# One fill fewer on GpSimd: the layers' gathers without the idle memset ahead of each group of four

## The chip, the cores and the metric

The kernel runs on one core of one Trainium2 chip. The metric is the device time of one execution in microseconds; smaller is better. The time before is the median of three runs.

The engines are named as in the profile: PE is TensorE's matmul and PEld its weight load, DVE is VectorE, ACT is ScalarE, POOL is GpSimd, SP is SyncE. A trailing q (ACTq, SPq) means that engine's instruction queue, which issues DMAs and semaphore operations.

## The reference

A graph network of five layers over 6250 nodes and 106250 edges, and behind it a feed-forward block with routed experts. The part that matters here is the sum over edges in each layer:

```python
for l in range(N_LAYERS):                       # 5 layers, HIDDEN = 256
    edge_fea = concatenate([edge_attr[:, 3:] @ ew1[l], edge_attr[:, 0:3] @ ew2[l]], axis=-1)
    msg = norm[:, None] * (h[row] + edge_fea)   # one row of h for each edge
    agg = segment_sum(msg, col, num_segments=n) # summed by the target node
    h = relu(concatenate([h, agg], axis=1) @ mlp_w[l] + mlp_b[l])
    h = batchnorm(h)                            # relu behind it, but not in the last layer
x = x + h
x = x + ffn(layernorm(x))                       # a shared expert, and 2 of 8 routed ones
```

## The kernel before

Nodes are held in 49 tiles of 128. A layer's sums are made in two ways. For 21 of the tiles (the dense ones) a table of edge counts is kept in HBM, 128 x 49 x 128 cells a tile; it is loaded in four parts of 12 or 13 blocks (`load`, L1326, DMAs of ACT's queue at L1335), and PE multiplies each block with the rows of one node tile that lie in SBUF (`dense_sums`, L1925, matmuls at L1941 and L1942; in the first layer at L1937 to L1939). For the other 28 tiles, and for edges that the tables miss, the rows of the source nodes are gathered: a **group** is K = 4 indirect DMAs of 128 rows each, issued by POOL (L1249), and PE sums a group with eight matmuls against one-hot matrices (`chunk`, L1870 and L1871; in the first layer L1865 to L1867). A layer has 124 groups.

The order of the work is written out by hand and held by semaphores. Gathered rows go into a ring of R = 4 slots, one for each group. Around one group:

- ACT copies the group's four columns of source indices into `index` (`indices`, L1279) and counts `index_ready`. In the first layer it waits for `group_done` of the slot's last use, later for `landed`. Between groups the same queue issues the loads of the dense table, and each of these waits until PE has used the part that it replaces.
- POOL waits for `index_ready`, and in layers after the first also for `group_done` (PE has done with the slot), and issues the four gathers.
- DVE builds the one-hot matrices (L1493) and counts `hot_in`; SP waits for the four gathers (`gathered[r]`) and, after the first layer, for `hot_in`, and then counts `landed` (L1187).
- PE waits for `landed` (in the first layer for `hot_in`), does its eight matmuls and counts `group_done`.

PE's order within a layer interleaves the groups with the parts of the dense sums (`unit`, L1970): part, some groups, part, and so on. POOL's loop runs over steps of four groups (31 steps a layer), r = 0 to 3 within one.

`idle` (L267) is a tile of 128 x 960 floats that nothing reads. POOL fills it with zeros in two places: in `rest` (L443), called between the scatters that build the dense tables, one fill for each four scatters, and in the layers ahead of each group of gathers (L1242), where a wait on `rested` (the count of fills done so far) stands before it. The two places of the layers' loop are these:

```python
pool.wait_ge(rested, now * R + (r + rests[0]))          # L1240
pool.memset(idle[:], 0.0).then_inc(rested, 1)           # L1242
pool.wait_ge(index_ready, now * R + (r + 1))            # L1243
pool.wait_ge(group_done, now * R + (r + 1))             # L1246, not in the first layer
pool.indirect_dma_start(got[:, j, :], None, rows, ...)  # L1249, four times
```

Of the kernel before, what the change touches and what calls it, by code (L numbers as in the profile page):

```python
# [34 lines left out]
R = 4  # L35
# [10 lines left out]
def build(nc, x, src, dst, attr, mlp_w, mlp_b, ew1, ew2, bn_g, bn_b,  # L46
# [49 lines left out]
    with ExitStack() as ctx:  # L96
        def sb(name, shape, dt=F32):
            return ctx.enter_context(nc.sbuf_tensor(name, shape, dt))

        def sem(name):  # L100
            return ctx.enter_context(nc.semaphore(name))
# [165 lines left out]
        idle = sb("idle", [P, REST_W])  # L267
        rested = sem("rested")
        rests = [0]
# [131 lines left out]
        def gated(engine):  # L401
            engine.sem_inc(gate, 1)
# [47 lines left out]
        def scatter_round(pool, j):  # L450

            for i in range(ND):
                if (j * ND + i) % BURST == BURST - 1:
                    rest(pool)
                if i % QT == 0:
                    n = 16 * min(QT, ND - i)
                    if j == 0:
                        pool.wait_ge(dense_zero[i // QT], n)
                    else:
                        pool.wait_ge(scattered[i // QT], n * j)  # L460
                pool.indirect_dma_start(dense, bass.IndirectOffsetOnAxis(ap=scatter_at[:, i, j:j + 1], axis=0), times[:, i, j:j + 1], None,  # L461
                                        element_offset=i * ROOM).then_inc(scattered[i // QT], 16)
# [15 lines left out]
        with nc.Block() as block:  # L478
            @block.sync
            def _(sp):  # L480
                sp.wait_ge(padded, 2)
                for d, s in [*edge_parts(dst, dst_int, 1), *edge_parts(src, src_int, 1)]:
                    sp.dma_start(s, d).then_inc(edges_in, 16)
                sp.wait_ge(padded, 3)
                for d, s in edge_parts(attr, attr_in, A):
                    sp.dma_start(s, d).then_inc(attr_loaded, 16)
                sp.wait_ge(padded, 5)
                load_w2(sp, 0)
                load_w1(sp, 0)
                sp.wait_ge(zeros_ready, 2)  # L490
                sp.wait_ge(windows_in, 16 * 2 * ND)
                for i in range(ND):
                    sp.dma_start(dense[i * ROOM:i * ROOM + CELLS, :].rearrange("(p f) a -> p (f a)", p=P), zeros.bitcast(BF16))\
                        .then_inc(dense_zero[i // QT], 16)
                sp.wait_ge(edges_in, 16 * 6)
                sp.wait_ge(attr_loaded, 16 * 3)
                sp.wait_ge(w1_in, 16)
                sp.wait_ge(w2_in, 48)
                for part in range(2):
                    sp.wait_ge(x_in[part], 16 * len(list(x_runs(part))))  # L500
# [287 lines left out]
        def pair_width(p):  # L788
            return min(2, NT - p * 2)
# [355 lines left out]
        def placed(engine, kind, a, b, slot):  # L1145

            return nc.Fori(a, b, engines=bass.OrderedEngineSet([engine.engine]), head_slot={kind: slot})

        def in_layers(engine, body):

            body(0, True, False)
            with engine.Fori(1, L - 1) as l:
                body(l, False, False)
            body(L - 1, False, True)

        def counter(engine, name):

            r = engine.alloc_register(name)
            engine.reg_mov(r, 0)
            return r  # L1160
# [6 lines left out]
        with nc.Block() as block:  # L1167
# [56 lines left out]
            @block.gpsimd  # L1224
            def _(pool):
                for j in range(ROUNDS[1], ROUNDS[2]):
                    scatter_round(pool, j)
                quad = counter(pool, "pool_quad")
                steps_h = pool.value_load(plan_h[:, NG + ND:NG + ND + 1], min_val=1, max_val=NT * MAXG)

                def layer(l, first, final):
                    if not first:

                        pool.wait_ge(rows_stored, l * (16 * ROW_STORES))
                        pool.wait_ge(edge_turned, -(-NBLOCK // 4))
                        gated(pool)
                    with placed(pool, mybir.EngineType.Pool, 0, steps_h, 0):
                        now = pool.snap(quad, min_val=0, max_val=MAX_ALL)
                        for r in range(R):
                            pool.wait_ge(rested, now * R + (r + rests[0]))  # L1240
                            gated(pool)
                            pool.memset(idle[:], 0.0).then_inc(rested, 1)  # L1242
                            pool.wait_ge(index_ready, now * R + (r + 1))  # L1243
                            gated(pool)
                            if not first:
                                pool.wait_ge(group_done, now * R + (r + 1))  # L1246
                                gated(pool)
                            for j in range(r * K, r * K + K):
                                pool.indirect_dma_start(  # L1249
                                    got0_words[:, j, 0:W0 // 2] if first else got[:, j, :], None, rows0 if first else rows,  # L1250
                                    bass.IndirectOffsetOnAxis(ap=index[:, j:j + 1], axis=0)).then_inc(gathered[r], 16)
                        pool.reg_add(quad, quad, 1)
                    if final:
                        pool.wait_ge(sum_done, l * NT + (NT - 1))
                        pool.memset(resid[:, NT - 1, :], 0.0).then_inc(pad_zero, 1)
                        return
                    for p in range(NPAIR):
                        w = pair_width(p)
                        pool.wait_ge(row_taken, l * NPAIR + p + 5)
                        gated(pool)  # L1260
                        pool.tensor_copy(high_parts[:, p * 2:p * 2 + w, D:2 * D], row_rest[:, p % 4, 0:w, :])\
                            .then_inc(rows_mid, 1)

                in_layers(pool, layer)

            @block.scalar
# [1470 lines left out]
```

## Time and profile before

| what | value |
|---|---|
| time, median of 3 runs | 6040.06 us (6037.97 to 6084.96) |
| the profiled execution: its span | 6748.5 us |
| PE busy | 5108.4 us (76%), 28701 matmuls |
| POOL busy | 3819.0 us (57%) |
| gathers at L1249 | 2480, 2358.2 us busy, 951 ns each |
| fills at L1242 | 620, 568.0 us busy, 916 ns each |
| DMA, mean over the span | 130 GB/s |

The profiled execution's span, from its first instruction to its last, is 708.4 us longer than the median of the timed runs; of what lies around the span the profile shows nothing. So durations read from the trace are those of a slower execution than the timed ones.

How to read the rows below: a row of the timeline gives the start and the length in us, the engine, the line and the operation, and in brackets how long the engine was idle before it and what ended that idle time ("issue" means that the profile shows nothing that was waited for; "remote" an update whose sender it doesn't show). In views of waits a row gives the engine and line that waited, what ended the waits, and the total in us, the number of times, and the longest.

### The profile page before, as it was taken

How to read it: one execution, taken by the hardware profiler on the slowest of the kernel's cores; microseconds unless marked ns; L12 is line 12 of the kernel's file. 1: busy time of each engine (PE TensorE's matmuls, PEld its weight loads, DVE VectorE, ACT ScalarE, POOL GpSimd, SP SyncE). 2: the span in 40 equal slices, each digit the busy share in tenths (PEclk: the TensorE clock that was granted, in tenths of full speed). 3: DMA queues.
4: the chain of work that ended last, by engine and by line, in shares of the span. 5: the costliest groups of instructions: out<-in, count | busy, mean ns of one | idle time of the engine just before them, and what ended most of it. 6: DMA issues, size and time to landing. Idle time of an engine off the chain costs nothing. (4 is left out here: it accounts for less than half of the span.)

```text
span 6748.5 us, 116211 instructions
## 1 busy us (share of the span) xinstructions
PE 5108.4 (76%) x28701; PEld 3388.2 (50%) x28958; DVE 2058.7 (31%) x4409; ACT 1068.2 (16%) x2670; POOL 3819.0 (57%) x3932
## 2 busy tenths in 40 slices
PE   1333467877778888788887888887888869999987
PEld 0222355555544444444444444444444448888876
DVE  7734533433442222322224222232222252000012
ACT  1523400000020000200002000020000032222221
POOL 2887866655567767567775767756777604000014
PEclk9985588888889999899998899998999979999999
DMA  7045154544455555555555555555555521111113
GB/s 266 0 69 149 42 139 137 141 134 122 119 164 166 164 158 161 145 158 166 159 169 148 164 159 161 163 140 171 165 161 164 147 94 67 47 59 57 48 49 91
DMA packets 448167, 874.84 MB, mean 130 GB/s; under 512 B 115986, under 2 KB 261272, under 8 KB 445002
## 3 DMA queue, kind: packets, MB, share of 16 engines
q0 software_dynamic: 184544, 526.38, 28.0%
q10 hardware_dynamic: 97068, 178.12, 9.0%
q1 hardware_dynamic: 166334, 167.82, 8.2%
q8 instruction: 87, 1.43, 0.1%
q14 instruction: 134, 1.10, 0.1%
HBM read 725.48 MB, written 146.57 MB: 129 GB/s over the span
## 5 line engine op out<-in xcount | busy, mean ns | idle before, releaser
L1249 POOL DMA_INDIRECT sets<-rows,index x2480 | 2358.2, 951 | 1305.3 <-issue 627.0
L1941 PE MATMUL bank<-resid,arena 128*128 128x512 bf16 x3920 | 1391.2, 395 | 102.0 <-issue 96.7
L1942 PE MATMUL bank<-sets,arena 128*128 128x256 bf16 x4116 | 1156.2, 281 | 114.7 <-issue 104.8
L1870 PE MATMUL bank<-sets,row_out 128*128 x2376 | 876.7, 403 | 248.8 <-issue 177.6
L1941 PEld LDWEIGHTS bank<-resid,arena 128*128 128x128 bf16 x4116 | 415.7, 101 | 669.9 <-issue 279.1
L1871 PE MATMUL bank<-sets,row_out 128*128 x2432 | 697.2, 287 | 54.8 <-issue 49.8
L2280 PE MATMUL bank<-sets,arena 128*128 128x256 f32 x2480 | 629.7, 387 | 56.7 <-ACT arena L2298 28.7
L461 POOL DMA_INDIRECT dense<-sets x399 | 508.3, 1274 | 222.2 <-issue 106.3
L1279 ACT ACTIVATE index<-arena x620 | 127.3, 205 | 3024.9 <-issue 1663.0
L1242 POOL MEMSET idle<- 128x960 f32 x620 | 568.0, 916 | 50.0 <-issue 27.2
L2280 PEld LDWEIGHTS bank<-sets,arena 128*128 128x128 f32 x2480 | 479.7, 194 | 130.6 <-issue 29.8
L1870 PEld LDWEIGHTS bank<-sets,row_out 128*128 x2432 | 245.6, 101 | 575.2 <-issue 375.5
L1942 PEld LDWEIGHTS bank<-sets,arena 128*128 128x128 bf16 x4116 | 415.1, 101 | 217.0 <-issue 162.6
L1571 DVE TENSOR_SCALAR summed<-bank,dinv 128x256 f32<-128x256 f32 x196 | 94.5, 482 | 1232.7 <-remote 722.1
L2298 ACT ACTIVATE arena<-bank,bias 128x256 f32<-128x256 f32 (+1 forms) x624 | 293.4, 473 | 939.7 <-PE bank L2271 833.9
L2271 PE MATMUL bank<-mix_w,sets 128*128 x1696 | 427.1, 385 | 1.6 <-DVE mix_w L2595 1.0
L1493 DVE SCALAR_TENSOR_TENSOR row_out<-bank,neg_base,arena 128x512 f32 x375 | 281.4, 751 | 396.2 <-issue 281.3
L1472 DVE TENSOR_TENSOR feat_t<-bank,feat_t 128x256 f32 (+1 forms) x245 | 103.5, 423 | 840.8 <-remote 583.5
L2127 POOL DMA_DIRECT2D sets<-in_L_ffn_W1p_dram x6 | 4.3, 722 | 606.4 <-PE bank L2635 606.4
L2271 PEld LDWEIGHTS bank<-mix_w,sets 128*128 128x128 f32 x1696 | 322.9, 193 | 45.7 <-issue 2.8
L1937 PE MATMUL bank<-resid,arena 128*128 128x256 bf16 x1029 | 304.9, 296 | 29.3 <-issue 28.9
L1871 PEld LDWEIGHTS bank<-sets,row_out 128*128 x2432 | 245.8, 101 | 143.9 <-issue 97.6
(401 smaller groups left out, 6437.8 us busy)
## 6 DMA issues: line engine op xcount, KB each, us to landing
arena<-dense ACTq DMA_DIRECT2D x315, 384.0 KB
arena<-dense ACTq DMA_DIRECT2D x105, 416.0 KB
sets<-rows,index POOLq DMA_INDIRECT x2480
dense<-arena SPq DMA_DIRECT2D x21, 1568.0 KB, 20.9
expert_in<-zero SPq DMA_DIRECT2D x14, 1024.0 KB
expert_out<-zero SPq DMA_DIRECT2D x14, 1024.0 KB
rows<-resid SPq DMA_DIRECT2D x36, 384.0 KB, 2.6
arena<-expert_in SPq DMA_DIRECT2D x54, 256.0 KB, 2.7
```

What stands on the lines that cost most here:

```text
L461: pool.indirect_dma_start(dense, bass.IndirectOffsetOnAxis(ap=scatter_at[:, i, j:j + 1], axis=0), times[:, i, j:j + 1], None, element_offs ...
L1242: pool.memset(idle[:], 0.0).then_inc(rested, 1)
L1249: pool.indirect_dma_start(got0_words[:, j, 0:W0 // 2] if first else got[:, j, :], None, rows0 if first else rows, bass.IndirectOffsetOnAxi ...
L1493: ins = dve.scalar_tensor_tensor(hot[:, ds(at, K), :], lanes, base, dst_here, ALU.subtract, ALU.is_equal)
L1870: pe.matmul(to[:, 0:2 * D], ones, rows_here[:, a:a + 2 * D], start=start, stop=False)
L1871: return pe.matmul(to[:, D:2 * D], ones, rows_here[:, a + 2 * D:a + HW], start=False, stop=stop)
L1937: pe.matmul(bank[:, 5, 0:D], cells, high_parts[:, s, 0:D], start=False, stop=False)
L1941: pe.matmul(bank[:, 5, 0:2 * D], cells, high_parts[:, s, :], start=t == 0, stop=False)
L1942: mm = pe.matmul(bank[:, 5, D:2 * D], cells, low_parts[:, s, :], start=False, stop=False)
L2271: mm = pe.matmul(bank[:, c % 4, 0:nt * P], w1[:, k, c * P:(c + 1) * P], rows_in(k), start=k == 0, stop=k == KD - 1)
L2280: mm = pe.matmul(bank[:, 4 + u, 0:D], hidden[:, c, u * P:(u + 1) * P], w2[:, c, :], start=c == 0, stop=c == KF - 1)
L2298: act.activation(hidden[:, c, 0:nt * P], bank[:, c % 4, 0:nt * P], ACT.Gelu, bias=bias(c)).then_inc(self.hidden_ready, 1)
```

## The change

In the layers' loop of POOL the wait on `rested` with its gate count, and the fill of `idle` behind it, are taken out. The waits for `index_ready` and `group_done` and the four gathers stay as they are. The fills between the scatters (`rest`, L448) stay.

```diff
                     with placed(pool, mybir.EngineType.Pool, 0, steps_h, 0):
                         now = pool.snap(quad, min_val=0, max_val=MAX_ALL)
                         for r in range(R):
-                            pool.wait_ge(rested, now * R + (r + rests[0]))
-                            gated(pool)
-                            pool.memset(idle[:], 0.0).then_inc(rested, 1)
                             pool.wait_ge(index_ready, now * R + (r + 1))
                             gated(pool)
                             if not first:
```

On POOL, at the head of the loop in the layers after the first, the instructions stood like this (a DMA row is the issue of that many gathers):

```order
L1237 UNCONDITIONAL_BRANCH
L1238 ISA
L1242 MEMSET idle 128x960 [waits rested]
L1243 REGISTER_ALU
L1249 DMA sets<-rows,index 128x768 [waits index_ready,group_done]
L1249 DMA sets<-rows,index 128x768 x3
L1240 REGISTER_ALU
```

With the change the same place on POOL (the line of the gathers is now L1246):

```order
L1237 UNCONDITIONAL_BRANCH
L1238 ISA
L1246 DMA sets<-rows,index 128x768 [waits index_ready,group_done]
L1246 DMA sets<-rows,index 128x768 x3
L1240 REGISTER_ALU
```

The fill and one register instruction are gone from each group; the gathers and their two waits stand in the same order. On the other engines only line numbers differ.

## Rows read from the trace of the kernel before

**Rows 1.** Page, part 1: busy time, share of the span, instructions, by engine.
```profile
PE 5108.4 (76%) x28701; PEld 3388.2 (50%) x28958; DVE 2058.7 (31%) x4409; ACT 1068.2 (16%) x2670; POOL 3819.0 (57%) x3932
```

**Rows 2.** Windows, the gather stretch of layers 0 to 4: length, engines, clock, DMA.
```profile
core 0: us, PE busy (x) PEld busy (x) DVE busy (x) ACT busy (x) POOL busy (x), PEclk, DMA share, GB/s
838.00:1827.00 989.00, 745.61 (x5090) 538.88 (x5090) 361.42 (x1131) 55.00 (x178) 587.81 (x621) 0.86 0.49 134
1914.00:2728.00 814.00, 657.53 (x3411) 357.31 (x3471) 189.38 (x322) 55.29 (x177) 584.12 (x620) 0.92 0.56 160
2805.00:3615.00 810.00, 657.49 (x3411) 355.29 (x3472) 190.42 (x325) 54.47 (x174) 584.30 (x620) 0.92 0.56 160
...
4580.00:5390.00 810.00, 655.62 (x3395) 355.95 (x3458) 185.32 (x315) 54.63 (x174) 583.90 (x620) 0.92 0.56 160
```

**Rows 3.** Page, part 5: the two groups of instructions that the change touches.
```profile
L1249 POOL DMA_INDIRECT sets<-rows,index x2480 | 2358.2, 951 | 1305.3 <-issue 627.0
...
L1242 POOL MEMSET idle<- 128x960 f32 x620 | 568.0, 916 | 50.0 <-issue 27.2
```

**Rows 4.** Timeline of POOL in layer 2: two fills, and one group between them.
```profile
2817.02 0.92 POOL L1242 MEMSET idle<- 128x960 f32 x1
2818.10 0.95 POOL L1249 DMA_INDIRECT sets<-rows,index  x1 [0.16 <-issue]
2819.36 0.94 POOL L1249 DMA_INDIRECT sets<-rows,index  x1 [0.30 <-issue]
...
2822.81 0.91 POOL L1242 MEMSET idle<- 128x960 f32 x1
```

**Rows 5.** Waits of POOL in the gather stretch of layer 2 (2805 to 3615).
```profile
POOL sets L1249 <- issue: 125.1, 431, 2.1
POOL sets L1249 <- PE bank L1871: 33.5, 17, 8.7
POOL sets L1249 <- remote: 33.4, 27, 1.4
POOL sets L1249 <- ACT index L1279: 32.0, 16, 3.6
```

**Rows 6.** Waits of PE in the same stretch of layer 2.
```profile
PE bank L1870 <- issue: 36.7, 43, 3.4
PE bank L1942 <- issue: 27.5, 44, 1.4
PE bank L1941 <- issue: 26.2, 43, 1.6
PE bank L1871 <- issue: 15.5, 32, 1.1
PE bank L1870 <- SPq L1187: 14.9, 6, 6.6
PE bank L1955 <- issue: 9.4, 9, 2.7
PE bank L1965 <- issue: 8.8, 10, 1.2
PE bank L1955 <- DVE summed L1574: 7.4, 4, 4.6
```

**Rows 7.** Timeline of PE at the start of layer 2: first matmul of groups one to three.
```profile
2813.82 0.60 PE L1870 MATMUL bank<-sets,row_out 128*128 x1 [6.62 <-SPq L1187]
...
2819.81 0.61 PE L1870 MATMUL bank<-sets,row_out 128*128 x1 [3.25 <-issue]
...
2825.42 0.61 PE L1870 MATMUL bank<-sets,row_out 128*128 x1 [2.87 <-issue]
```

**Rows 8.** Waits of POOL in layer 0 (838 to 1827).
```profile
POOL sets L1249 <- ACT index L1279: 269.0, 80, 15.2
```

**Rows 9.** Timeline of POOL among the early scatters, around one fill.
```profile
162.35 0.92 POOL L448 MEMSET idle<- 128x960 f32 x1
163.44 2.01 POOL L461 DMA_INDIRECT dense<-sets  x1 [0.17 <-issue]
165.75 2.77 POOL L461 DMA_INDIRECT dense<-sets  x1 [0.30 <-issue]
```

**Rows 10.** Windows, the feed-forward part (columns as in rows 2).
```profile
5400.00:6748.00 1348.00, 1210.63 (x5502) 1021.19 (x5502) 261.07 (x709) 341.51 (x707) 202.68 (x212) 0.94 0.20 64
```

**Rows 11.** Waits of PE in the feed-forward part.
```profile
PE bank L2280 <- issue: 18.4, 5, 6.6
```

## What the change does to the time: the prediction

> **What bounds the kernel now.** I read the page's busy times first, then the windows by layer, then the waits of POOL and of PE within one layer, and last the timelines at the places that these name. PE is busy for 76% of the span and POOL for 57% [rows 1], so an average over the whole says that POOL has room. It hasn't where the change is. All 2480 gathers and 620 fills [rows 3] lie in the five gather stretches [rows 2], and there the two engines are near each other: in layer 2 PE is busy for 657.49 of 810 us and POOL for 584.30. To POOL's busy time belong the gaps between its instructions. In an undisturbed stretch a fill starts at 2817.02 and the next at 2822.81 [rows 4]: 5.79 us for one group, and 124 groups at that pace take 718 us of the 810. The rest, 92 us, is POOL waiting: 33.5 + 33.4 + 32.0 = 98.9 us in 17 + 27 + 16 = 60 waits, all of them at the first gather of a group, thus behind a fill [rows 5]. PE's idle time in the same stretch is 810 - 657.49 = 152.5 us. Of this 14.9 us is named as SP's `landed`, and 36.7 us stands ahead of L1870, the first matmuls of a group, with no name [rows 6]; together 51.6 us that can be a wait for gathers. At L1942, L1941, L1871, L1955 and L1965 there are 27.5 + 26.2 + 15.5 + 9.4 + 8.8 = 87.4 us with no name. So in this execution PE and POOL wait for each other by turns, with PE slightly the later one.
>
> Layers 1 to 4 are alike (814, 810 and 810 us in the rows shown). Layer 0 is another case: POOL waits there 80 times, 269.0 us, for ACT's indices [rows 8], which in that layer follow PE's `group_done`. It has time to spare.
>
> **The change part by part.** Taken away are 620 fills of 916 ns, 568.0 us of POOL's busy time [rows 3], and the wait on `rested`, which has no time of its own in these rows. Nothing is added. What POOL gains on one group: fill and the gap behind it, 0.92 + 0.16, go, and an ordinary gap of 0.30 comes between the last gather of a group and the first of the next [rows 4]. That is 1.08 - 0.30 = 0.78 us, a group in 5.01 us in place of 5.79. If POOL set the pace everywhere, 620 x 0.78 = 484 us would be the most that the change can give.
>
> A group whose first gather waits behind the fill gains nothing directly, because its wait gets longer by what the fill gets shorter. In layer 2 these are 60 of 124. The other 64 start as soon as the fill is over: 64 x 0.78 = 50 us. Seen from PE, the most is the 51.6 us of possible waits for gathers. Not all of that can go: the 43 idle times ahead of L1870 average 0.85 us, and I take 0.4 us of each for PE's own reading of its loop counts from the plan, a choice between 0 and 0.85. Then 51.6 - 17 = 34 us are waits for rows. Between 34 and 50 I take 40 us a layer.
>
> At the start of each layer the gain is the surest. PE has nothing to do but wait for its first groups: 6.62, 3.25 and 2.87 us [rows 7], at POOL's pace, with the first fill in front. There each group comes 0.78 us sooner, some 4 us a layer; this is part of the 40.
>
> For layer 0 I take 4 us for the same start; the bounds are 0 and 44 groups that do not wait x 0.78 = 34 us.
>
> The sum for the profiled execution: 4 x 40 + 4 = 164 us, from 6748.5 to about 6585.
>
> **From the profile to the timed runs.** The median is 708.4 us below the span, so something in the trace is slower than in the runs that count. The only idle time of that kind that I find is PE's unnamed one: 87.4 us in a layer, where the feed-forward part has 18.4 us in 1348 [rows 6, 11]. Suppose it isn't there in the timed runs. PE's floor without any wait for gathers is then 810 - 87.4 - 51.6 = 671 us a layer, and POOL's is 718 us with the fills and 124 x 5.01 = 621 without. POOL would be the pacer before and PE after, and the gain 718 - 671 = 47 us. If POOL is also quicker in the timed runs it is less. Both views lead to about the same 40 us, so I carry 164 us over unchanged: 6040 - 164 = 5876, rounded to **5875 us**, 2.7% faster.
>
> What is late next: PE itself, and behind it the sums that DVE takes out of PSUM (7.4 us at L1955 [rows 6]). POOL then waits for `group_done` more often.
>
> **What the fill could be good for.** Among the early scatters the fill costs nothing: a scatter takes 2.77 us there, and the one behind a fill 2.01 [rows 9]. The fill and the gap at its side are taken from a wait inside the next DMA instruction, since the queue behind it is full. If the gathers were limited in the same way, taking out the fill would lengthen the gather behind it by as much. They are not, at the present pace: their mean is 951 ns [rows 3], the same ahead of and behind a fill [rows 4], and the stretch uses 0.56 of the DMA engines' time [rows 2]. That the pace of 5.01 us a group is also carried I infer from the gathers within a group, which already follow each other at 1.26 us.
>
> A gather brings 128 rows of 768 two-byte values, 197 KB, and the dense tables come over ACT's queue at the same time. The Trainium skill, page "DMA: Bandwidth & Descriptors", section "Issuing engines are not separate DMA queues", says that DMAs of all issuing engines run on the same 16 DMA engines and interleave; by it closer gathers push the dense loads back, which speaks against the change. It would be the fourth case below, and the trace of before can't show whether it happens.
>
> **The rivals.**
> 1. *Within 1%: PE is the pacer in the timed runs too.* For it: PE's 152.5 us of idle time in layer 2 are mostly no waits for gathers, and 60 of 124 fills end in a wait. Then only the starts of the layers gain: 5 x 4 = 20 us, **6020 us**. Against it: the 708.4 us. Chance 0.28.
> 2. *The full gain: POOL paces every group of layers 1 to 4.* 4 x 124 x 0.78 = 387 us and up to 34 us in layer 0: about **5620 us**. Against it: PE's floor of 671 us lies above POOL's 621. Chance 0.10.
> 3. *The change doesn't reach the engine at all*, because the gather behind takes the time over, as in rows 9: 6040 us, and it is counted with the first.
> 4. *Slower: closer gathers crowd the transfers that PE needs.* The place is PE's unnamed idle time ahead of dense and gather matmuls. It is 87.4 us at a DMA share of 0.56 and, scaled to 810 us, 18.4 x 810 / 1348 = 11 us at a share of 0.20 [rows 2, 6, 10, 11]. If transfers cause it, one hundredth of share costs (87.4 - 11) / 36 = 2.1 us a layer. A pace of 5.01 for 5.79 raises the share by at most 16% of 0.56, that is 0.09: 19 us a layer, less than the 40 gained. It decides from 40 / 9 = 4.4 us a hundredth, twice that slope. At three times the slope it costs 57 us a layer, a net loss of 17 us in each of four layers; at 3.2 times it is 20 us, and the time **6120 us**. For it: the feed-forward part is nearly free of such idle time. Against it: nothing in the rows ties one of these idle times to a transfer. Chance 0.12.
>
> **How the numbers follow.** My forecast has 0.50, with its own range from 5780 (70 us a layer, between my 40 and the full 97) to 5975 (15 us a layer). The cases with 0.10 and 0.12 at the two ends may lie outside, so the range runs from 5720 to 6060: it holds the forecast and the first and third rival, 0.78. A measurement of this kernel can tell about 1% from no change, 60 us. Faster by over 1%: 0.50 + 0.10 = 0.60. Within 1%: 0.28. Slower by over 1%: 0.12.
>
> **What would show it.** In the profile after: no L1242; a group of four gathers every 5.0 us where POOL doesn't wait, gathers still at 0.95 us each; POOL's waits in a layer up from 98.9 us and more than 60 of them; PE's waits at L1870 down from 51.6 to 20 us or less; the first groups of a layer 5.0 us apart at PE; the stretches of layers 1 to 4 shorter by about 40 us and layer 0 by next to nothing. The gathers growing beyond 1 us would show that the queue took the time back. PE's unnamed idle time growing beyond 87.4 us would show the fourth case. The forecast is wrong if the stretches keep their length while POOL waits more (first rival), or if PE's waits for gathers fall and another wait of PE's takes their place.

## The result, and the profile after

The changed kernel takes 5688.17 us (median, 5684.95 to 5729.13); the kernel before, run beside it, takes 6061.41 us (6037.97 to 6084.96). The ratio is 0.9385, with the interval 0.9337 to 0.9433: 6.2% faster. The forecast was 5875 us with a range from 5720 to 6060, so the gain was more than twice the forecast, and the time lies below the range. Here the executions of either kernel come in two groups, 6038 to 6040 and 6083 to 6085 us before, 5685 to 5688 and 5729 us after; like compared with like, the change gives 352 to 355 us, or 5.8%.

The profile that the prediction rests on spans 6748.5 us, and no timed run of that kernel is near it. A second profile of the same kernel, taken as the first experiment, spans 6090.8 us, which lies among the timed runs. It is the one to compare with, and both stand here.

Below is the page's part 1, first for the kernel after, then for the kernel before in its second profile (columns as in [rows 1]).

```profile
PE 4735.0 (83%) x28957; PEld 3318.7 (58%) x28958; DVE 2043.6 (36%) x4409; ACT 1068.0 (19%) x2670; POOL 3220.3 (57%) x3312
```

```profile
PE 4835.7 (79%) x28957; PEld 3347.7 (55%) x28958; DVE 2052.1 (34%) x4409; ACT 1067.3 (18%) x2670; POOL 3838.1 (63%) x3932
```

POOL has lost 3932 - 3312 = 620 instructions, the fills. Its share fell from 63% to 57%.

The windows over the gather stretch, layers 0, 1, 2 and 4, kernel after (columns as in [rows 2]):

```profile
816.00:1528.00 712.00, 635.22 (x5090) 503.80 (x5088) 351.90 (x1131) 54.92 (x177) 474.05 (x496) 0.98 0.66 185
1617.00:2251.00 634.00, 594.75 (x3463) 349.89 (x3461) 188.17 (x322) 54.86 (x176) 469.48 (x496) 0.98 0.70 204
2331.00:2964.00 633.00, 596.63 (x3466) 350.01 (x3463) 189.48 (x325) 54.46 (x174) 469.29 (x496) 0.97 0.70 204
3759.00:4396.00 637.00, 595.27 (x3457) 349.64 (x3458) 184.43 (x313) 54.41 (x174) 469.19 (x496) 0.97 0.69 203
```

And in the second profile of before, layers 0 and 2:

```profile
860.00:1594.00 734.00, 638.78 (x5088) 506.26 (x5086) 358.66 (x1131) 54.91 (x177) 587.29 (x619) 0.97 0.65 179
...
2481.00:3200.00 719.00, 622.54 (x3468) 358.77 (x3467) 189.53 (x324) 54.32 (x174) 584.20 (x620) 0.93 0.62 180
```

Layer 2 takes 719 us before and 633 after. In the first profile it took 810 [rows 2]. From the first gather's start to the last gather's end, the five layers take, in us:

| | layer 0 | 1 | 2 | 3 | 4 |
|---|---|---|---|---|---|
| before, first profile | 981 | 812 | 808 | 810 | 808 |
| before, second profile | 733.2 | 716.9 | 717.1 | 717.0 | 719.0 |
| after | 710.5 | 632.5 | 632.1 | 633.9 | 636.0 |

Between the last two rows lie 22.7 us in layer 0 and 84.4 + 85.0 + 83.1 + 83.0 = 335.5 us in layers 1 to 4, together 358 us. Behind the layers hardly anything differs: the feed-forward part takes 1294 us before and 1291 us after. The start, up to the first gather, takes 860 us in the second profile of before and 817 us in the profile after, but that isn't the change: the kernel after has a start of 857 us in another profile (r9). The two lengths of the start part the two groups of times: the execution of 817 us took 5688.48 us in all, and that of 857 us took 5725.6. A later measurement of both kernels gave 6046.22 us for before and 5688.76 us for after, 357.5 us apart. The gather stretches account for all of it.

What POOL does in layer 2, in the timeline (start, duration, then the idle time before it), kernel after:

```profile
2336.24 0.95 POOL L1246 DMA_INDIRECT sets<-rows,index  x1 [0.30 <-issue]
2337.49 0.95 POOL L1246 DMA_INDIRECT sets<-rows,index  x1 [0.30 <-issue]
2338.74 0.94 POOL L1246 DMA_INDIRECT sets<-rows,index  x1 [0.30 <-issue]
2339.99 0.95 POOL L1246 DMA_INDIRECT sets<-rows,index  x1 [0.30 <-issue]
2341.24 0.95 POOL L1246 DMA_INDIRECT sets<-rows,index  x1 [0.30 <-issue]
```

From 2336.24 to 2341.24 there are four gathers, thus 5.00 us a group, against 5.79 us in [rows 4]. No seam between two groups is seen any more, and no gather has grown.

The waits of POOL in that stretch, kernel after (what waited and for what: us in total, times, longest), and then those of before in its second profile. They answer to [rows 5]:

```profile
POOL sets L1246 <- issue: 149.9, 452, 12.3
POOL sets L1246 <- PE bank L1868: 16.9, 26, 2.8
POOL sets L1246 <- ACT index L1276: 8.4, 18, 2.1
```

```profile
POOL sets L1249 <- issue: 111.6, 368, 0.3
POOL sets L1249 <- POOL idle L1242: 19.4, 120, 0.2
POOL idle L1242 <- DMA rows<-sets: 11.5, 1, 11.5
POOL sets L1249 <- PE bank L1871: 2.1, 7, 0.3
```

In the second profile of before no wait is longer than 0.3 us, except the 11.5 us ahead of the layer's first fill. So once the layer has begun POOL doesn't wait: the rows of 0.2 and 0.3 us are the gaps between its instructions. In the first profile it waited 60 times, for 98.9 us [rows 5]. And 124 groups at 5.79 us make 718 us, which is the layer's length. POOL sets the pace of layer 2 before the change, in every group.

The waits of PE in the same stretches, after and then before in its second profile. They answer to [rows 6]:

```profile
PE bank L1867 <- SPq L1187: 30.4, 15, 5.6
PE bank L1952 <- issue: 0.8, 2, 0.5
PE bank L1867 <- issue: 0.6, 3, 0.2
```

```profile
PE bank L1870 <- SPq L1187: 94.5, 30, 6.5
PE bank L1955 <- issue: 1.2, 3, 0.4
PE bank L1870 <- issue: 0.3, 1, 0.3
```

PE waits for gathered rows (SP's `landed`, L1187) and for nothing else: 94.5 us before, 30.4 after. The unnamed idle time of [rows 6], 87.4 us in the first profile, is 1.2 us here. That is what the first profile hid: PE looked late because PE itself was slow in that execution. POOL was not: a fill takes 0.92 us and an undisturbed group 5.79 us in both. What slowed PE no row shows.

### The profile page after: what moved, and what is told of

The parts are those of the page before. It is cut to its first block and busy times, and to the rows that moved or that the text cites. A ratio compares the mean times of both kernels' runs of the same rounds, so it can differ in the third digit from the quotient of the medians.

```text
span 5686.8 us, 114607 instructions
## 1 busy us (share of the span) xinstructions
PE 4735.0 (83%) x28957; PEld 3318.7 (58%) x28958; DVE 2043.6 (36%) x4409; ACT 1068.0 (19%) x2670; POOL 3220.3 (57%) x3312
## 5 line engine op out<-in xcount | busy, mean ns | idle before, releaser
L1246 POOL DMA_INDIRECT sets<-rows,index x2480 | 2351.4, 948 | 954.3 <-issue 732.5
L1939 PE MATMUL bank<-sets,arena 128*128 128x256 bf16 x4116 | 1129.8, 274 | 0.0
L1867 PE MATMUL bank<-sets,row_out 128*128 x2432 | 847.5, 390 | 156.5 <-SPq L1187 154.9
L1868 PE MATMUL bank<-sets,row_out 128*128 x2432 | 679.0, 279 | 0.0
L2277 PE MATMUL bank<-sets,arena 128*128 128x256 f32 x2480 | 617.2, 382 | 8.5 <-DVE resid L2315 8.5
L461 POOL DMA_INDIRECT dense<-sets x399 | 480.1, 1203 | 221.6 <-issue 106.2
L1867 PEld LDWEIGHTS bank<-sets,row_out 128*128 x2432 | 241.2, 99 | 447.9 <-issue 212.0
L1934 PE MATMUL bank<-resid,arena 128*128 128x256 bf16 x1029 | 282.8, 275 | 9.6 <-issue 9.6
L1935 PE MATMUL bank<-resid,arena 128*128 128x256 bf16 x1029 | 282.8, 275 | 0.0
L1936 PE MATMUL bank<-sets,arena 128*128 128x256 bf16 x1029 | 282.6, 275 | 0.0
```

Of the source, the lines that this page charges most:

```text
L1246: pool.indirect_dma_start(got0_words[:, j, 0:W0 // 2] if first else got[:, j, :], None, rows0 if first else rows, bass.IndirectOffsetOnAxi ...
L1867: pe.matmul(to[:, 0:2 * D], ones, rows_here[:, a:a + 2 * D], start=start, stop=False)
L1868: return pe.matmul(to[:, D:2 * D], ones, rows_here[:, a + 2 * D:a + HW], start=False, stop=stop)
L1934: pe.matmul(bank[:, 5, 0:D], cells, high_parts[:, s, 0:D], start=False, stop=False)
L1935: pe.matmul(bank[:, 5, 0:D], cells, high_parts[:, s, D:2 * D], start=False, stop=False)
L1936: mm = pe.matmul(bank[:, 5, 0:D], cells, low_parts[:, s, :], start=False, stop=t == NT - 1)
```

## The experiments

Theory A: POOL's issue sets the pace of layers 1 to 4 before the change and nearly so after it, and a fill is paid there in full. Theory B, the prediction's: PE sets the pace or shares it, and shorter fills turn mostly into longer waits of POOL. Each run tells one piece apart. r2, r7 and r8 are edits of the kernel before, r3, r4, r5, r6 and r10 of the kernel after; all but r5 and r8 compute the same.

**r1: the kernel before, once more.** No edit; the purpose is a second profile.

> The kernel before, unchanged, for a second profile. Theory A (POOL's issue of gathers paces layers 1 to 4 in the runs that are timed, and the first profile was an execution in which PE lost time that has no name): span about 6040 us, layers 1 to 4 at about 124 x 5.79 = 718 to 730 us each in place of 810, PE's unnamed idle time near zero, over 100 of 124 fills in a layer followed by a gather without a wait. Theory B (PE's unnamed idle time belongs to the kernel with the fills and the change took it away): layers 1 to 4 still about 810 us, unnamed idle time of PE still some 87 us a layer.

Measured: 6092.51 us. Seven timed runs of the same kernel beside it took 6043.93 to 6107.99 us, so this execution is an ordinary one. Its profile is the one shown above: once a layer has begun, POOL doesn't wait in layers 1 to 3 and waits twice in layer 4, 2.0 us at the longest, and PE waits for rows. The first profile's picture of two engines that wait by turns doesn't come back.

**r2: half a fill ahead of each group.**

```
-                            pool.memset(idle[:], 0.0).then_inc(rested, 1)
+                            pool.memset(idle[:, 0:REST_W // 2], 0.0).then_inc(rested, 1)
```

> The fill in the layers is 480 columns wide in place of 960, about 0.46 us. Theory A: a group takes 5.01 + 0.46 + 0.16 - 0.30 = 5.33 us on POOL, so layers 1 to 4 are 124 x 0.32 = 40 us longer than without the fill, and the whole is 5688 + 4 x 40 = 5848 us, up to 20 more from layer 0: a ratio to the kernel before of 0.965. Theory B' (PE is the pacer once the fill is gone, and POOL has slack): a fill of 0.32 us net a group is mostly hidden, below 5750 us.

Measured: 5855.28 us, ratio 0.9637 (0.9575 to 0.9698). The timeline of POOL, one group:

```profile
2442.32 0.52 POOL L1242 MEMSET idle<- 128x480 f32 x1
2443.00 0.95 POOL L1249 DMA_INDIRECT sets<-rows,index  x1 [0.16 <-POOL idle L1242]
...
2447.70 0.52 POOL L1242 MEMSET idle<- 128x480 f32 x1
```

A group takes 5.38 us, and 124 of them 667 us; the layers 1 to 4 take 666.1 to 668.1 us. A fill got shorter by 0.40 us and a group by 0.41: it came back in full, group by group. (Of the times of r2 two are 41 us below the other two, as with the other kernels; the stretches carry the reading.)

**r4: two fills ahead of each group.**

```
+                            for twice in range(2):
+                                pool.wait_ge(rested, now * (2 * R) + (2 * r + twice + rests[0]))
+                                gated(pool)
+                                pool.memset(idle[:], 0.0).then_inc(rested, 1)
```

> Two fills of 960 columns ahead of each group, in all layers. Theory A: a group takes 5.79 + 0.92 + some 0.1 = about 6.8 us on POOL; layers 1 to 4 are 124 x 1.0 = 125 us longer than before, layer 0 at least 124 x 6.8 = 843 us: about 6040 + 500 + 100 = 6640 us. Theory B': with PE as a second limit in the kernel before, the same, so this run tells only that a fill is paid in full in that direction. Layer 0 tells more: by theory A it stays near its length until POOL's 124 groups are longer than what it waits for.

Measured: 6699.22 us, in one run. The timeline of POOL, from one group to the next:

```profile
2719.14 0.90 POOL L1243 MEMSET idle<- 128x960 f32 x1 [0.15 <-POOL idle L1243]
...
2724.89 0.92 POOL L1243 MEMSET idle<- 128x960 f32 x1
2725.95 0.90 POOL L1243 MEMSET idle<- 128x960 f32 x1 [0.15 <-POOL idle L1243]
```

From the second fill of one group to the second of the next lie 6.81 us here. Over the whole layer it is 852 / 124 = 6.87. Here layer 0 is as long as the others (853.0 against 850.5 to 852.0 us): with enough fills POOL sets the pace there too. With r1, r2 and the kernel after, a layer takes 852, 717, 666 and 632 us for two, one, a half and no fill. With fills that is within 1% of 124 times the group's own length (844, 718 and 667 us). Without a fill it is 632 against 124 x 5.01 = 621: 11 us are left over, and r5 shows what they are.

**r7: a fill of 8 columns.**

```
-                            pool.memset(idle[:], 0.0).then_inc(rested, 1)
+                            pool.memset(idle[:, 0:8], 0.0).then_inc(rested, 1)
```

> The fill in the layers is 8 columns wide. What a group costs is then its four gathers and the gaps: 4 x 0.95 + 3 x 0.30, the gap of 0.16 behind the fill in place of 0.30, and the fill itself, which I take as 0.05 to 0.15 us. Theory A: 4.91 to 5.01 us a group on POOL and so 5640 to 5690 us, the same as without the fill or a little less. If it is clearly slower, at 5750 us or more, then a part of the fill's price is not its columns but the wait on its count and the break between the gathers.

Measured: 5693.09 us, ratio 0.9427 (0.9391 to 0.9464). The timeline of POOL:

```profile
2506.03 0.13 POOL L1242 MEMSET idle<- 128x8 f32 x1
2506.35 0.95 POOL L1249 DMA_INDIRECT sets<-rows,index  x1 [0.18 <-POOL idle L1242]
...
2511.06 0.12 POOL L1242 MEMSET idle<- 128x8 f32 x1
```

The time lies just above the 5640 to 5690 us that were expected. The group is 5.03 us long. The fill's 0.12 us and the gap of 0.18 behind it stand where a gather's usual gap of 0.30 would. So the wait on `rested`, the instruction and the count cost nothing that shows: only the 0.78 us of the full fill beyond that gap is paid.

**r3: the fills in layer 0 alone**, on the kernel after.

```
+                            if first:
+                                pool.wait_ge(rested, now * R + (r + rests[0]))
+                                gated(pool)
+                                pool.memset(idle[:], 0.0).then_inc(rested, 1)
```

> The fill of 960 columns stands in the first layer alone. Theory A: layer 0 waits for ACT's indices, so the fill costs little there, 0 to 35 us: 5690 to 5725 us. Theory C (each of the 620 fills costs its 0.78 us wherever it stands): 124 x 0.78 = 97 us more than without, 5785 us.

Measured: 5717.03 us, ratio 0.9442 (0.9377 to 0.9506). Layer 0 takes 734.1 us where the kernel after has 710.5, and layers 1 to 4 take 630 to 635 us, as after. So the fills of layer 0 are worth about 24 us by the stretches. The times are 29 us apart, but the intervals of the two ratios overlap, and the kernel before was some 9 us slower in the measurement of r3 than in that of the kernel after (6044 to 6051 against 6038 and 6040 us in the lower of the two groups), so they only agree with it.

**r8 and r5: less work for PE**, in the kernel before (r8) and after (r5). In layers 1 to 4 the second matmul of each dense block is left out, so the low part of the rows is missing from the dense sums.

```
-                                pe.matmul(bank[:, 5, 0:2 * D], cells, high_parts[:, s, :], start=t == 0, stop=False)
-                                mm = pe.matmul(bank[:, 5, D:2 * D], cells, low_parts[:, s, :], start=False, stop=False)
+                                mm = pe.matmul(bank[:, 5, 0:2 * D], cells, high_parts[:, s, :], start=t == 0, stop=False)
```

> The kernel before, with its fills, without PE's second matmul of each dense block in layers 1 to 4 (the low part of the rows is left out of the dense sums): about 112 us of PE's time fewer a layer. Theory A (POOL paces layers 1 to 4, PE has room): no change, 6040 us, a ratio of 1.00; the gather stretches stay at 717 us. The prediction's reading (PE slightly the later one of the two): several tens of us a layer less, 5900 us or below.

> The changed kernel without PE's second matmul of each dense block in layers 1 to 4 (the low part of the rows is left out of the dense sums): 1029 matmuls of 256 columns fewer a layer, about 112 us of PE's time a layer. Theory A (POOL still paces layers 1 to 4 with the fill gone): the gather stretches lose only what POOL still waits for PE, 632 us less 124 x 5.01 = 621, thus up to 11 us a layer: 5640 to 5690 us in all. Theory B' (PE is the pacer once the fill is gone): up to 100 us a layer less, about 5300 us.

Measured: r8 takes 6061.93 us, ratio 1.001 (0.9982 to 1.0039). The window over layer 2 of r8, and PE's wait in it:

```profile
2482.00:3199.00 717.00, 534.99 (x2405) 264.81 (x2454) 189.38 (x324) 54.42 (x174) 582.90 (x620) 0.89 0.61 180
```

```profile
PE bank L1870 <- SPq L1187: 173.2, 70, 7.7
```

PE is busy for 622.54 - 534.99 = 88 us less than in r1, waits 173.2 - 94.5 = 79 us longer, and the layer keeps its length: 715.6 us from its first gather to its last, against 717.1. This settles who paces layers 1 to 4 before the change: not PE.

r5 takes 5659.15 us, ratio 0.938 (0.9339 to 0.9421). Its layers 1 to 4 take 624.6 to 625.7 us where the kernel after has 632.1 to 636.0: 7 to 10 us a layer, 34 us in four. The ratios' intervals overlap, so the stretches carry this: in five profiles of kernels without a fill in these layers and with all of PE's work (after, r3, r6, r9, r10) they lie between 629 and 637 us. The times agree, three of four at 5656 to 5662 us where no run of the kernel after is below 5681. The waits of POOL in layer 2 of r5, and of PE:

```profile
POOL sets L1246 <- ACT index L1276: 10.4, 21, 2.2
POOL sets L1246 <- PE bank L1868: 5.7, 17, 0.8
```

```profile
PE bank L1867 <- SPq L1187: 110.7, 48, 8.6
```

Less the ordinary gap of 0.30 us for each, POOL waits 16.9 - 26 x 0.30 = 9.1 us for PE and 8.4 - 18 x 0.30 = 3.0 us for ACT's indices in the kernel after, and 5.7 - 17 x 0.30 = 0.6 us for PE and 10.4 - 21 x 0.30 = 4.1 us for ACT in r5. So after the change POOL still sets the pace; in layer 2 PE costs it about 9 us, and ACT 3.

**r9 and r10: the fills between the scatters taken out too.** r9 is the kernel after once more. r6 and r10 are the kernel after with this edit, on two chips:

```
-                if (j * ND + i) % BURST == BURST - 1:
-                    rest(pool)
```

> The changed kernel, and the fills between the scatters out as well. In the profile of the changed kernel the scatters of 480 to 704 us stand behind a full queue (one in four takes 3.5 us), where a fill costs nothing, and the last 18 sets of four run freely. Theory A (a fill costs its 0.78 us only where POOL's next instruction isn't limited by something else): 18 x 0.78 = 14 us, up to 30 with earlier free stretches: 5660 to 5675 us. Theory C (each fill costs 0.78 us wherever it stands): 99 x 0.78 = 77 us, 5610 us. Theory D (the fills keep the scatter queue from filling up, which is slower): above 5688 us.

> The changed kernel, unchanged, beside the next one: 5690 us, a ratio of about 0.94.

> The changed kernel without the fills between the scatters too, beside the changed kernel on the same chip. Theory A: 14 to 35 us below the changed kernel, about 5655 us. If the two are equal, the first measurement's difference came from the start of the run, whose length differs by some 40 us between executions.

Measured: r6 5653.67 us, ratio 0.935 (0.9328 to 0.9373). On another chip, side by side: r9 5688.76 us, ratio 0.9398 (0.9359 to 0.9436), and r10 5656.15 us, ratio 0.9336 (0.9304 to 0.9368). The two intervals touch, but all six times of r10 (5653.66 to 5660.34) lie below all six of r9 (5681.92 to 5728.57). With no fill at all the kernel is 33 us faster than the kernel after by the medians. r10 came out as expected by theory A, and r6 a little below its 5660 to 5675 us. The windows over the start, up to layer 0's first gather, of r9 and of r10:

```profile
0.00:857.00 857.00, 264.04 (x3329) 196.48 (x3331) 476.47 (x838) 291.52 (x756) 616.40 (x519) 0.80 0.37 104
```

```profile
0.00:787.00 787.00, 265.03 (x3328) 196.96 (x3330) 470.11 (x838) 291.93 (x756) 531.63 (x420) 0.82 0.41 113
```

The 519 - 420 = 99 fills between scatters are gone; at 0.78 us each they would be 77 us. With these fills the start takes one of two lengths, 815 to 819 or 857 to 860 us (845 in the first profile), and 786 or 788 us in both profiles without them. The starts of the scatters show where the two lengths part (us, from the traces):

| | from the 1st scatter to the 58th | from the 58th to the last |
|---|---|---|
| after (short start) | 110.0 (119.35 to 229.35) | 580.0 (to 809.34) |
| r9 (long start) | 154.7 (119.12 to 273.85) | 576.0 (to 849.86) |
| r6, no fill | 160.4 (119.23 to 279.63) | 499.1 (to 778.73) |
| r10, no fill | 160.4 (119.06 to 279.47) | 500.8 (to 780.30) |

Among the first 57 scatters a fill costs nothing when the scatters are long. The timeline of r9 and then of r10 there:

```profile
181.17 0.92 POOL L448 MEMSET idle<- 128x960 f32 x1
182.25 2.01 POOL L461 DMA_INDIRECT dense<-sets  x1 [0.17 <-issue]
...
193.48 0.92 POOL L448 MEMSET idle<- 128x960 f32 x1
```

```profile
180.94 2.77 POOL L459 DMA_INDIRECT dense<-sets  x1 [0.30 <-issue]
...
193.25 2.77 POOL L459 DMA_INDIRECT dense<-sets  x1 [0.30 <-issue]
```

A fill and four scatters take 12.31 us in r9, and four scatters alone take 12.31 us in r10. In the short start of the kernel after these scatters are quicker, 1.31 us in the median against 2.76 in r9; why, the rows don't show. From the 58th scatter on, the 85 fills there are paid: without them this part is 75 to 81 us shorter than in r9 and in the kernel after, where 85 x 0.78 = 66 us would be the price of a fill ahead of a gather. (The nine later profiles with fills have 575.6 to 580.5 us there, the first profile of before, slow elsewhere, 557.9.) The timeline of the scatters near 580 us, in r9 and then in r10:

```profile
578.30 2.94 POOL L461 DMA_INDIRECT dense<-sets  x1 [0.30 <-issue]
581.24 0.92 POOL L448 MEMSET idle<- 128x960 f32 x1
...
586.12 3.15 POOL L461 DMA_INDIRECT dense<-sets  x1 [0.30 <-issue]
```

```profile
577.74 2.81 POOL L459 DMA_INDIRECT dense<-sets  x1 [0.30 <-issue]
...
585.90 2.94 POOL L459 DMA_INDIRECT dense<-sets  x1 [0.30 <-issue]
```

In r9 four scatters and a fill take 7.82 us from one long scatter to the next, in r10 five scatters take 8.16 us: 1.96 us a scatter against 1.63. The expectation of r6 took these long scatters for a place where a fill costs nothing, and it was wrong there. So the 33 us are no price of 99 fills. Against the long starts of r9 (5725.6 and 5728.57 us) r10 is 71 us faster, against the short ones (median 5683.9) 28 us, because the short start saves 110.0 against 160.4 us in its first 57 scatters and pays its fills behind them. Neither profile without fills has the short start, and none of the 12 times of r6 and r10 lies apart from the others; whether the fills make the short start possible stays open.

## Why the prediction was wrong, step by step

**The fill's price.** 1.08 - 0.30 = 0.78 us a group, thus a group in 5.01 us, was right: the timeline after shows 5.00 us. Right, too, that gathers stay at 0.95 us (948 ns on average after) and that the pace inside a group carries over from one group to the next. r2, r4 and r7 show the price at three other sizes.

**Who pays it.** The step that failed is "Between 34 and 50 I take 40 us a layer". It measured 83 to 85 us. The 40 us were carried over to the timed runs as they stood, and they rest on two readings of the first profile. The first is that 60 of 124 groups wait behind their fill [rows 5] and so gain nothing directly. In that trace 51 of the 60 waits stand at the first gather of a group, 24 of them named as PE or ACT and 27 as "remote", and the other nine within groups; in layer 2 of r1 no group waits. The second is that only 51.6 us of PE's idle time can be waits for gathers [rows 6]: in r1 they are 94.5 us, all of them named as SP's `landed`. Both counts belong to an execution in which PE was slow, so that PE and POOL waited by turns; in r1 POOL is the later one in every group of layer 2.

**The floor of PE.** The paragraph on the timed runs saw that the 708 us between span and median must sit somewhere, and guessed that PE's unnamed 87.4 us were not in the timed runs. That was right (1.2 us in r1). But it was only one part of what was slow. The same stretch holds fewer busy microseconds of PE as well: 622.54 in r1 against 657.49 [rows 2], with 3468 and 3411 matmuls recorded, at granted clocks of 0.93 and 0.92. "PE's floor ... 671 us" is thus too high: after the change the whole layer takes 633 us, and 633 - 30.4 - 1.4 = 601 us of it are no waits of PE's. The floor lies below POOL's 621, not above, and the argument "47 us" and the one against the second rival fall with it. That 47 us came out close to the 40 was no second witness: both were worked out from the same slow stretch.

**Layer 0.** 4 us were forecast, between bounds of 0 and 34; r3 gives about 24, the profiles before and after 23. Again the first profile misled: the 269.0 us in 80 waits of POOL for ACT's indices [rows 8] are 20.3 us in 15 waits in r1. There POOL paces nearly all of layer 0 as well (733 us, and 124 x 5.79 = 718). Without the fills the wait comes up, and limits the gain:

```profile
POOL sets L1246 <- ACT index L1276: 102.6, 58, 9.0
```

This is the wait for ACT in POOL's list for layer 0 of the kernel after. Less the ordinary gaps it is 102.6 - 58 x 0.30 = 85 us, nearly all of the 710.5 - 621 = 90 us that layer 0 takes over POOL's own time. 23 us gained of 97 possible: in this layer another engine takes over.

**POOL's waits.** "up from 98.9 us and more than 60 of them" has the wrong sign against the first profile: after the change they are 16.9 + 8.4 = 25.3 us in 44 waits, and 44 x 0.30 = 13 us of that are the gaps that stand between any two gathers. The direction is right against r1, from nothing to 12 us, and these 12 us are about what a layer takes over POOL's own 621.

**PE's waits.** "down from 51.6 to 20 us or less" was missed as well: PE's waits for groups at this place are 30.4 + 0.6 = 31.0 us after the change, down from 94.8 in r1. The first groups of layer 2 do come about 5.0 us apart at PE, at 2338.61, 2343.66 and 2348.59.

**The rivals.** The second, POOL pacing every group, had a chance of 0.10 and was the mechanism: 5620 us was its time. The time came out 68 us above that; 62 us of it are that layers 1 to 4 gave 336 of its 387 us and layer 0 gave 23 of its 34. The prediction thus named the mechanism that the runs show, and gave it the smallest of its chances. The first, PE as the pacer, is refuted by r8. The third is refuted by the timeline after: no gather took the fill's time over. For the fourth, closer gathers crowding the dense loads, the DMA share did go up, from 0.62 to 0.70, well beyond the 0.56 of [rows 2], but PE's unnamed waits in layer 2 stay at 0.8 + 0.6 us and no wait of PE's there names a load. "2.1 us a layer" for each hundredth of share was a slope through two points, and one of them, the 87.4 us, belonged to the slow execution. By the Trainium skill, page "DMA: Bandwidth & Descriptors", section "Issuing engines are not separate DMA queues", DMAs that ACT, SP or POOL start run on the same 16 DMA engines and interleave. What the prediction hung on that rule, dense loads pushed back by closer gathers, shows in none of PE's waits of layer 2 at the share of 0.70.

**The range.** "5780 (70 us a layer ...)" is a slip: 6040 - 4 x 70 is 5760. It doesn't matter for the outcome, which lies below both.

**The fills among the scatters.** That a fill costs nothing there [rows 9] was right for the first 57 scatters where these are long, as r9 and r10 show (12.31 us with and without), and wrong for the scatters behind them. The reason given, a full queue, is an inference: no row shows how full the queue is.

**What stays open.** What slowed PE in the execution of the first profile, and why the start has two lengths, was not tried.

## What to carry to other kernels

Lay the profiled execution's span beside the timed median first. Here they differed by more than a tenth, and its waits were not those of the runs that count. A forecast from such a profile should give the bound by the pacer's own instructions (here groups x 0.78 us) a good share of the chance, even where the waits speak against it. An engine that is busy for 63% of the span, as POOL is in r1, can still pace every group of a stretch: the gaps between its instructions count. Compare gaps plus busy time of one step, times the number of steps, with the length of the stretch. To find the pacer on the chip, take work away from the other candidate: r8 gave PE a seventh less to do and the time didn't move.

## What the runs showed of the hardware that was not expected

A fill's cost is not its duration: fills of 0.92, 0.52 and 0.12 us lengthen a group from 5.00 us to 5.79, 5.38 and 5.03, thus by 0.79, 0.38 and 0.03 us. The rows show why: the gather behind a fill starts after a gap of 0.16 to 0.18 us where the one behind a gather has 0.30, and the fill itself starts without a gap.

In these four profiles PE's mean granted clock in layer 2 goes with how much PE waits for rows there: 0.89 with 173.2 us of waits (r8), 0.93 with 94.5 (r1) and with 110.7 (r5), and 0.97 with 30.4 (after). These are means over a stretch between the two levels of 1.2 and 2.4 GHz, as shares of the upper one. So PE's clock rose with the change, and its busy time for the same matmuls went from 622.54 to 596.63 us. And PE's work is not a fixed floor: with the same matmuls left in, r5 is busy for 509.73 us in layer 2, where r8, which waits more, needs 534.99:

```profile
2323.00:2950.00 627.00, 509.73 (x2450) 257.97 (x2449) 189.55 (x325) 54.45 (x174) 469.89 (x496) 0.93 0.70 206
```

That is the window over layer 2 of r5 (columns as in [rows 2]). A floor of PE that is worked out by subtracting its waits in a slow stretch comes out too high for a quicker one.
